# Four stages in one program per engine, with work drawn over the two seams that were left

**Profile.** How to read it: one execution, slowest core, us unless ns; L and a number is a source line. 1 busy time by engine, 2 the same in 40 slices (tenths; PEclk the granted TensorE clock), 3 DMA queues, 4 the chain that set the end, 5 groups by cost and what they waited for, 6 DMA issues and landing times. The chain is left out here.

```text
span 2537.9 us, 46611 instructions
## 1 busy us (share of the span) xinstructions
PE 2427.8 (96%) x14544; PEld 2107.4 (83%) x14544; DVE 1911.5 (75%) x3637; ACT 1673.3 (66%) x2887; POOL 1496.3 (59%) x1519
## 2 busy tenths in 40 slices
PE   7999899999999999999999999999999689959999
PEld 7888778888888888888888888888888589848888
DVE  4777677878878788787887878878788676736665
ACT  2455577878878777787877878878778533323333
POOL 2233377787677876878768777777776344412221
PEclk9999999999999999999999999999999899969999
DMA  3322531222212222122221222212221244321111
GB/s 131 142 99 91 176 115 42 84 77 81 92 42 83 80 77 92 42 83 83 75 91 42 83 83 75 91 42 88 78 75 51 87 164 153 100 89 34 50 50 42
DMA packets 128666, 212.73 MB, mean 84 GB/s; under 512 B 7652, under 2 KB 90776, under 8 KB 119960
## 3 DMA queue, kind: packets, MB, share of 16 engines
q1 hardware_dynamic: 128536, 211.36, 25.8%
HBM read 112.77 MB, written 48.23 MB: 63 GB/s over the span
## 5 line engine op out<-in xcount | busy, mean ns | idle before, releaser
L1295 DVE TENSOR_REDUCE a_nmax<-a_sc 128x1 f32<-128x1024 f32 x512 | 626.8, 1224 | 256.6 <-PE a_sc L1374 248.4
L1223 POOL TENSOR_SCALAR a_pr<-a_pr,a_rden 128x1024 f32<-128x1024 f32 x512 | 576.2, 1126 | 274.3 <-DVE a_rden L1300 204.0
L1147 ACT ACTIVATE a_pT<-a_tr 128x512 fp32r<-128x512 f32 x1024 | 559.9, 596 | 209.4 <-PE a_tr L1386 203.4
L1306 DVE TENSOR_TENSOR a_pT<-a_tr,a_pT 128x512 fp32r<-128x512 f32 x1024 | 650.4, 677 | 16.3 <-ACT a_pT L1147 16.3
L1410 PE MATMUL a_ov<-a_pT,a_v_s 128*128 128x512 f32 x2048 | 598.8, 414 | 2.4 <-DVE a_half L1286 1.4
L1153 ACT ACTIVATE a_pr<-a_sc,a_nmax 128x1024 f32<-128x1024 f32 x512 | 573.9, 1121 | 32.9 <-DVE a_nmax L1295 29.5
L1374 PE MATMUL a_sc<-a_k_s,a_q_s 128*128 128x512 f32 x2048 | 555.0, 393 | 8.1 <-DMA a_k_s<-a_k_s 7.8
L1386 PEld LDWEIGHTS a_tr<-f_ident,a_pr 128*128 128x128 f32 x4096 | 473.9, 140 | 91.5 <-DVE a_pT L1306 18.4
L1386 PE MATMUL a_tr<-f_ident,a_pr 128*128 128x128 f32 x4096 | 537.7, 273 | 8.6 <-DVE a_pT L1306 8.5
L1374 PEld LDWEIGHTS a_sc<-a_k_s,a_q_s 128*128 128x128 f32 x2048 | 380.9, 188 | 89.4 <-DMA a_k_s<-a_k_s 8.0
L1410 PEld LDWEIGHTS a_ov<-a_pT,a_v_s 128*128 128x128 f32 x2048 | 346.3, 189 | 53.2 <-issue 4.9
(11 more groups left out here) (221 smaller groups left out, 3216.6 us busy)
## 6 DMA issues: line engine op xcount, KB each, us to landing
a_z_s<-zT SPq DMA_DIRECT2D x32, 1024.0 KB, 7.4
a_k_s<-a_k_s SPq DMA_DIRECT2D x64, 512.0 KB, 5.6
a_wqk_s<-w_split SPq DMA_DIRECT2D x64, 256.0 KB, 3.1
a_v_s<-a_v_b SPq DMA_DIRECT2D x16, 1024.0 KB, 4.6
att<-a_ao SPq DMA_DIRECT2D x32, 512.0 KB, 2.9
m_att_in<-att SPq DMA_DIRECT2D x16, 1024.0 KB, 5.4
a_wv_s<-w_split SPq DMA_DIRECT2D x17, 512.0 KB, 3.8
zT<-f_zT SPq DMA_DIRECT2D x8, 1024.0 KB, 3.9
```

The source lines that it names most:

```text
L1147: act.activation(pT[:, (u // 4) % 2, 0, 4 * part:4 * part + 4, (u % 4) * P:(u % 4 + 1) * P], tr[:, part].rearrange("p (t q) -> p t q", t=4 ...
L1223: pool.tensor_scalar(pr[:, k % NP], pr[:, k % NP], rden[:, k % NP:k % NP + 1], 1.0, ALU.mult, ALU.mult).then_inc(s["normed"], 1)
L1295: dve.tensor_reduce(nmax[:, k % NP:k % NP + 1], sc[:, k % 2], AX.X, ALU.max, negate=True).then_inc(s["negmax"], 1)
L1306: dve.tensor_tensor(to[:, 1], tr[:, part].rearrange("p (t q) -> p t q", t=4), to[:, 0].bitcast(F32), ALU.subtract).then_inc(s["tr_lo"], 1)
```

**Old kernel.**

- median of 3 runs: 2539.2 us (2539.13 to 2540.71)
- the profiled execution, its time: 2539.88 us
- its span: 2537.9 us
- granted TensorE clock, mean: 0.983 of full speed
- TensorE busy: 2427.8 us (96%)
- VectorE (DVE) busy: 1911.5 us (75%)
- ScalarE (ACT) busy: 1673.3 us (66%)
- GpSimd (POOL) busy: 1496.3 us (59%)
- TensorE busy and its clock, 1980 to 2000 us: 19.25 of 20 us, 1.00
- 2000 to 2020 us (attention ends): 8.09 of 20 us, 0.81
- 2020 to 2040 us (MLP's loads and splits): 6.08 of 20 us, 0.50
- 2240 to 2260 us (MLP ends): 6.80 of 20 us, 0.67
- 2260 to 2280 us (last FFN's loads, splits, gates): 10.98 of 20 us, 0.59
- 2300 to 2340 us: 39.80 of 40 us, 1.00

**Computes.**

```python
x = x + 0.5 * ffn(layernorm(x))        # gate: sigmoid, top 2 of 8 experts; plus one shared expert; exact gelu
x = x + attn(layernorm(x))             # below
x = x + 0.5 * ffn(layernorm(x))        # the same weights as the first

def attn(x):                           # 4 batches x 1024 tokens, 16 heads of 64
    q, k, v = (ln_c(x) @ W_c + b_c for c in "qkv")
    p = softmax(q @ k.T / 16 + mask)
    h = (p @ v) @ Wo + bo + x
    return gelu_tanh(ln_m(h) @ W1 + b1) @ W2 + b2 + h
```

**Modification.** All four stages become one program per engine. Each stage is now a set of functions, and the last FFN calls the MLP, which calls the attention, which calls the first FFN; each is given a dictionary of functions of the next stage (`ahead`) that it calls at set points of its own last steps. Tiles are laid out at fixed places, so that the next stage's tiles stand beside those that are still in use. The first FFN stores its split weights, and the last FFN loads them back in place of loading and splitting again. The core of the diff, with the change of indentation left out:

```diff
 # FFN, SyncE
+        def keep_weights():
+            sp.wait_ge(s["w1_lo"], 1)
+            sp.dma_start(kept["w1"], w1p[:].bitcast(F32)).then_inc(s["kept"], 16)
+            sp.dma_start(kept["sel"], sel[:].bitcast(F32)).then_inc(s["kept"], 16)
+            sp.wait_ge(s["w2_lo"], 1)
+            sp.dma_start(kept["w2"], w2p[:].bitcast(F32)).then_inc(s["kept"], 16)
+
+        def weights_back():
+            sp.wait_ge(whole.ffn_sems["kept"], 48)
+            sp.dma_start(w1p[:].bitcast(F32), kept["w1"]).then_inc(s["w1_back"], 16)
+            sp.dma_start(sel[:].bitcast(F32), kept["sel"]).then_inc(s["w1_back"], 16)
+
+        def second_back():
+            sp.dma_start(w2p[:].bitcast(F32), kept["w2"]).then_inc(s["w2_back"], 16)
+            sp.wait_ge(s["xn"], 1)
+            sp.dma_start(xin[:, 1], rows_of(src, 1)).then_inc(s["x_in"], 16)
+
+        def rows_ahead():
+            sp.dma_start(xin[:, 0], rows_of(src, 0)).then_inc(s["x_in"], 16)
...
+        if tail:
+            first_loads()
+        else:
+            whole.mlp["sync"](sp, dict(weights=weights_back, second=second_back, rows=rows_ahead))
             body(0, 0)
...
             body(1, 1)
+        if tail:
+            keep_weights()
             with sp.Fori(0, (NB - 4) // 2) as it:
...
 # the other engines of the last FFN
+            whole.mlp["scalar"](act, dict(xt_hi=lambda: xt_hi(0, 0)))
+            whole.mlp["gpsimd"](pool, dict(pad=pad, x_rstd=lambda: x_rstd(0), expneg=lambda: expneg(0)))
+            whole.mlp["vector"](dve, dict(x_stats=lambda: x_stats(0, 0), x_norm=lambda: x_norm(0, 0, True),
+                                          xt_lo=lambda: xt_lo(0, 0), neg_logits=lambda: neg_logits(0), gates=gates_ahead))
+            whole.mlp["tensor"](pe, dict(transposes=lambda: transposes(0, xn, s["xn"], s["xT_ps"]), logits=lambda: logits(0, 0)))
+            pe.wait_ge(s["w1_back"], 32)
...
 # attention: its last iterations
+                if last:
+                    ahead["rows"]()
                 store(it - 1, 1, it * 2)
...
+                ahead["loads"]()
                 store(it, 0, it * 2 + 1)
                 if ends(it):
+                    ahead["values"]()
                     return
...
+                if last and k < 2:
+                    ahead["att_hi"](k)
...
+                if ends(it) and k >= STEPS:
+                    ahead["weights"](k - STEPS)
...
+                if ends(it) and k == STEPS + 6:
+                    ahead["b1"]()
+                if last and 2 < k < 5:
+                    ahead["att_lo"](k - 3)
...
+                if ends(it) and k == STEPS + 4:
+                    ahead["b1"](pj)
...
 # MLP, SyncE
+        def first_loads():
+            sp.dma_start(w1_in[:], w["w1m"]).then_inc(s["w_in"], 16)
...
+            sp.wait_ge(a["att_out"], 16 * PAIRS)
+            sp.wait_ge(a["wv_in"], 16 * (B * PAIRS // 2 + 1))
+            load_att(0, 0)
+
+        def second_loads():
+            sp.wait_ge(a["pv"], PAIRS * B * 4 - 4)
+            load_att(0, 1)
+
+        def row_loads():
+            sp.wait_ge(a["sc"], B * H * S // P)
             sp.dma_start(xin[:, 0], rows_of(x1, 0)).then_inc(s["x_in"], 16)
...
+        whole.att["sync"](sp, dict(loads=first_loads, values=second_loads, rows=row_loads))
+        sp.wait_ge(s["w_ready"], 3)
+        ahead["weights"]()
...
+            if isinstance(i, int) and i == NB - 2:
+                sp.wait_ge(s["att_lo"], NB * 2)
+                sp.wait_ge(s["res_out"], 16 + 16 * 2)
+                ahead["rows"]()
...
+            if isinstance(i, int) and i == NB - 1:
+                sp.wait_ge(s["proj"], NB)
+                ahead["second"]()
...
 # MLP, GpSimd: the splits of wo, w2 and w1, called by the attention at its last steps
+        def weights(n):
+            half = PAIRS // 2
+            if n == 1:
+                pool.wait_ge(s["w_in"], 16 * NW)
+                pool.wait_ge(a["sc"], B * H * S // P - S // P * 2)
+            if n in (1, 2):
+                g = slice((n - 1) * half, n * half)
+                pool.tensor_scalar(wo[:, 0, g], wo_in[:, g], 1.0, 1.0, ALU.mult, ALU.mult).then_inc(s["w_hi"], 1)
...
 # MLP, TensorE
+            if isinstance(i, int) and i == NB - 1:
+                pe.wait_ge(s["h"], NB)
+                ahead["transposes"]()
             if has(i):
                 pe.wait_ge(s["hn"], i + 1)
...
+            if isinstance(i, int) and i == NB - 1:
+                ahead["logits"]()
```

More of the change, by code:

```diff
@@ L208, in ffn_phase @@
[L208 to L237, removed]
+        ln = m.sb("ln", [P, 3, DC, 2], room=rooms.small)
+        c_in = m.sb("c_in", [P, 3, PAIRS], room=rooms.small)
+        zst6 = m.sb("zst6", [P, NT, 6], room=rooms.small)
+        zmv = m.sb("zmv", [P, NT, 2], room=rooms.small)
+        zrs = m.sb("zrs", [P, NT], room=rooms.small)
+        zshift = m.sb("zshift", [P, NT], room=rooms.small)
@@ new lines, in ffn_phase @@
+        HID_BANK, GBC_BANK, ACC_BANK, AUX_BANK = 0, 2, 4, 6
+    else:
+        rooms.small.at = kept["small"]
+        rooms.tail.skip(4)
+        rooms.first.skip(16)
+        ident, b2s, mhalf, b1, gwp = (kept[x] for x in ("ident", "b2s", "mhalf", "b1", "gwp"))
+        rsc, iota, ebase = (kept[x] for x in ("rsc", "iota", "ebase"))
+        w1p = m.sb("w1p", [P, 2, DC * NE * HID], F32R, room=rooms.loads)
+        w2p = m.sb("w2p", [P, 2, NE * D], F32R, room=rooms.wide)
+        xres = m.sb("xres", [P, NT, D], room=rooms.wide)
+        res = m.sb("res", [P, NT, D], room=rooms.wide)
+        sel = m.sb("sel", [P, E * P], F32R, room=rooms.tail)
+        gpad = m.sb("gpad", [P, NT, P], room=rooms.tail)
+        xin = m.sb("xin", [P, 2, NT, D], room=rooms.xin)
+        xT = m.sb("xT", [P, 2, DC, 2, BT], F32R, room=rooms.rows)
+        xn = m.sb("xn", [P, NT, D], room=rooms.second)
+        gst = m.sb("gst", [P, 2, BT], F32R, room=rooms.second)
+        hp = m.sb("hp", [P, 3, 2, BT], F32R, room=rooms.first)
+        act_out = m.sb("act_out", [P, 3, BT], room=rooms.first)
+        gated = m.sb("gated", [P, 3, BT], room=rooms.first)
+        HID_BANK, GBC_BANK, ACC_BANK, AUX_BANK = 2, 0, 6, 4
@@ L272, in store_rows @@
[L272 to L305, removed]
@@ L472, in body, with pad @@
[L472 to L480 removed]
+            pool.memset(ebase[:], E_NUM)
+        def pad():
+            pool.memset(gpad[:], 0.0).then_inc(s["padded"], 1)
+            pool.wait_ge(s["padded"], 1)
+            pool.memset(gpad[:, :, 3 * E:3 * E + 2], 1.0).then_inc(s["padded"], 1)
+            pool.wait_ge(s["padded"], 2)
@@ L481, in _, with body @@
+        def body(i, par, first, last):
+            if not last:
+                x_rstd(i + 1)
+            if tail and not first:
+                z_rstds(i - 1, 0)
+            if not last:
+                expneg(i + 1)
+            if tail and not first:
+                z_rstds(i - 1, 1)
+        if tail:
+            first_fills()
+            pad()
             x_rstd(0)
             expneg(0)
-            over_blocks(pool, body)
-            if tail:
-                WHOLE[-1].rest["z_rstds"] = lambda which: z_rstds(NB - 1, which)
@@ new lines, in on_vector, with gates_ahead, body @@
+        else:
+            def gates_ahead():
+                dve.wait_ge(s["padded"], 2)
+                choices(0)
+                gates(0)
+            whole.mlp["vector"](dve, dict(x_stats=lambda: x_stats(0, 0), x_norm=lambda: x_norm(0, 0, True),
+                                          xt_lo=lambda: xt_lo(0, 0), neg_logits=lambda: neg_logits(0), gates=gates_ahead))
+        def body(i, par, first, last):
+            for e in range(NE):
+                if not shared(e):
+                    gating(i, e)
+                if e == 1 and not first:
+                    result(i - 1)
+                if e > 0:
+                    lo(i, e - 1)
+                elif not first:
+                    lo(i - 1, NE - 1)
+                if e == 0:
+                    gate_stack(i, par)
+                if not last:
+                    if e == 0:
+                        x_stats(i + 1, 1 - par)
+                    if e == 1:
+                        x_norm(i + 1, 1 - par, False)
+                    if e == 2:
+                        xt_lo(i + 1, 1 - par)
+                    if e == 4:
+                        neg_logits(i + 1)
+                if tail and not first:
+                    if e == 3:
+                        z_stats(i - 1)
+                    if e == 5:
+                        zz_stats(i - 1)
+                if not last:
+                    if e == 7:
+                        choices(i + 1)
+                    if e == 8:
+                        gates(i + 1)
+                if tail and not first and e == 8:
+                    for c in range(DC):
+                        zt_lo(i - 1, c, aux[:, c])
+                if tail and first and e == 0:
+                    qkv_bias()
+                if tail and first and e == 2:
+                    dve.wait_ge(s["qkv_in"], 80)
```

(333 more changed lines are left out.)

2153 lines of the change are left out of this document (948 added, 1205 removed).

**After the run.** Faster: a run takes 2.2% less time than it did.

| | before | after |
|---|---|---|
| median | 2539.95 us (4 runs, 2539.13 to 2541.38) | 2484.32 us (4 runs, 2480.43 to 2486.44) |
| the profiled execution, its span | 2537.9 us | 2478.6 us |
| mean granted TensorE clock | 0.983 | 0.996 |
| TensorE busy | 2427.8 us | 2415.1 us |
| span less TensorE busy | 110.1 us | 63.5 us |

The ratio is 0.9781, 95% interval 0.9767 to 0.9795: the kernel is 2.2% faster, 55.6 us by the medians. The profiled execution of after is the one of 2480.43 us, the fastest of the four, so the two traces differ by 59.3 us. Of these, 46.6 us are time in which TensorE stood still, and 12.7 us are the same 14544 matmuls taking less, at a higher clock.

The account below looks back on a forecast made before the run. TensorE sets the pace inside stages and stands still at the two seams, where the change acts. 2539 - 24 - 32 + 3 = 2486 us, shaded to 2488 us for small stalls; range 2474 to 2507.

Parts of the forecast that it names:

- First seam: Attention's last matmuls to MLP's first projection: 28 - 5 - 1 = 22 us gained, plus about 2 us of clock.
- 2 us from the clock: MLP's first projection no longer runs at a reduced clock (0.50 in 2020 to 2040), about 2 us gained.
- the 5 us: Attention ends 5 us later, as two ACT and two DVE splits go into its last steps, where DVE is nearly full.
- Second seam: MLP's last matmuls to last FFN's third expert: 33 us and 3 us of clock, less 4 us, gives 32 us.
- 3 us of clock: On both sides of the seam between MLP and last FFN, 3 us gained from the clock.
- The term of the transposes: Transposes and logits of the last FFN, put into the MLP, cost 4 us.
- Late rows: 5.2 MB of split weights stored in first stage, loaded in MLP: about 20 us of queue each way, mostly hidden; 3 us lost.
- The way to a slower kernel: Queue waits of some 20 us in both stages, falling clock, attention splits costing 20 us: about 2546 us; chance of slower 0.03.

**Why the prediction was right in its main steps, and where it was off.**

The forecast was 2488 us (2474 to 2507); measured were 2484.3 us, 55.6 us less than before.

**The cause.** At two places, between attention and MLP and between MLP and last FFN, TensorE stood still while the next stage's weights and rows were loaded, split and gated. That work is now done inside the stage before, beside its matmuls. With both groups of calls put back behind their stages, and the single program, the tile layout and the stored weights kept, the kernel took 2538.95 us, 0.9994 of the kernel before (0.9985 to 1.0004). So the drawing ahead carries the gain, and single program, tile layout and stored weights together bring nothing net that can be measured. What each of the three brings alone is not shown: that run lost 3.2 us up to the end of the MLP against the kernel before and won 4.2 us at the second seam, where the loaded split weights take two large splits off VectorE. With only the first seam put back it took 2512.1 us, with only the second 2511.8 us.

**First seam: 24 us forecast.** The step was: 28 us of gap, less 5 us by which the attention ends later, less 1, and 2 us from the clock. The gap closed entirely, the attention ended 5.1 us later, and VectorE's first row sum in the MLP came 25.4 us earlier. That the 5 us came out is partly luck. They were put down to two ACT and two DVE splits in attention steps where DVE is nearly full. DVE's two splits ran beside matmuls and cost nothing. ACT's held the last chain by 1.3 us (DVE waits 1.53 us for ACT where it waited 0.84 before), and the last 16 matmuls behind the longer wait took 1.6 us more. The rest stands before that chain, and 1.7 us of it is a term that the forecast did not have: the 16 matmuls for the MLP's bias, now run by the attention, where TensorE was busy without a gap.

**Second seam: 32 us forecast.** The step was: 37.3 us between the MLP's last matmuls and the third expert's become about 4, which is 33; 3 us of clock; less 4 us for transposes and logits put into the MLP's last block. The 37.3 us became 4.3. The transposes and logits are put between the second last block's output matmuls and the last block's hidden layer, and made that stretch 1.8 us longer (4.25 instead of 2.45 us), not 4: TensorE waited there 1.57 us for VectorE before, and waits 0.70 us now. The clock gave about the 3 us: the MLP's last two groups of output matmuls took 13.5 us together instead of 16.2, and 0.6 us more came behind the third expert. The seam gave 34.6 us in the profiled execution. The term of the transposes was mis-sized by 2.2 us, which is most of the 2.6 us by which the seam's sum was short.

**Late rows: 3 us forecast**, for 5.2 MB of split weights that are stored in the first stage and loaded in the MLP. They cost about 1 us. The MLP's second row sum lost 2.1 us of the lead: VectorE waits 1.48 us for GpSimd's sum on the z rows, and GpSimd had waited 6.3 us for their load, a wait that the kernel before does not have inside the MLP. The load was issued at 2027.43, behind the weights and the third block's attention rows, so that the queue is the likely reason. At the third row sum the 2 us were made good. From the first row sum to the last, 0.8 us stay lost, and the first FFN ended 0.4 us later.

**The way to a slower kernel** that the forecast named (2546 us: 20 us of waits for the queue in each of two stages, and 20 us from splits in full attention steps) did not happen. The attention ended 5.1 us later, and the loads of 2.9 MB went out at 2022.64, beside the first projection, when the second block's attention rows had landed already.

**What was not foreseen** is the difference between the traces' 59.3 us and the medians' 55.6. The other three executions of after took 2484 to 2486 us and have no trace. In all four runs that put calls back, one pair of splits on VectorE near the MLP's end was held up by GpSimd for 1.7 to 2.2 us, and in the one with the first seam put back this cost 4.3 us; in the profiled execution of after it was not. A loss of that size would fit the slower executions of after, but that they have it is not shown.

**What to carry to other kernels.**

Look at each seam between stages in its own stretch: a kernel that is 96% busy on TensorE had 49.0 of its 110.1 us of standstill in two gaps (24.4 us in the 28.0, 24.6 us in the 37.3). Follow the chain that ends last through the seam before moving anything: here it went through first rows, logits, a slow power and the gates, and loading the weights early left the gap at 32.9 us instead of 33.1 without it. Merging programs is the means for such moves; without them it brought nothing that can be measured. And look at what TensorE does where small matmuls are put: 3.0 us of transposes and logits put where it waited for VectorE cost 1.8 us, while 1.84 us of bias matmuls put where it was busy without a gap cost 1.7 us.

**What the runs showed of the hardware.**

**VectorE and GpSimd hold each other up, but not for the whole of every instruction.** The same pair of splits (two instructions, 1.29 us in the profiled execution of after; one alone takes 0.69 us) took 3.44 us in the run with the first seam put back. Its timeline:

```profile
2219.28 3.44 DVE L1853 TENSOR_TENSOR m_hid_s<-m_act_out,m_hid_s 128x512 fp32r<-128x512 f32 x2 [0.66 <-ACT m_hid_s L1736]
2219.49 2.68 POOL L1835 TENSOR_TENSOR m_xin<-m_xin,m_h 128x1024 f32<-128x1024 f32 x1
...
2222.77 8.12 PE L1968 MATMUL m_acc<-m_w,m_hid_s 128*128 128x256 f32 x48 [4.77 <-DVE m_hid_s L1853]
```

VectorE ends 0.55 us after GpSimd does (2222.72 and 2222.17). A second split adds 0.60 us to a pair (1.29 less 0.69), so this fits a second split that starts about when GpSimd's sum is over. The same 0.55 us stand in the run with both seams put back and in the one with only rows and gates late. In the run with the second seam put back GpSimd's sum began 0.50 us ahead of the pair, and the pair ended 1.16 us after it, which fits both splits behind the sum. TensorE waits 4.77 us instead of 2.62 us for it, and the matmuls behind the longer wait take 8.12 us instead of 6.03 us. In the profiled execution of after GpSimd's sum came 0.8 us after the last split's start, and hit the normalisation of the next rows (3.46 us, while the next such one, at 2198.23, took 1.37), which nobody waited for.

The Trainium skill, page "SBUF — State Buffer", section "Who interferes with whom", says that VectorE and GpSimd share one pair of ports, that this is "an exclusive lock", and that a VectorE instruction with two inputs in SBUF wants it as well. For GpSimd's sum the trace agrees, with the 0.55 and 1.16 us above. For its power it does not go so far: in the profiled execution of after the power runs from 2205.94 to 2211.38, and a split like those above, with both inputs in SBUF, starts inside it and takes its usual 0.69 us:

```profile
2209.56 0.69 DVE L1846 TENSOR_TENSOR m_hid_s<-m_act_out,m_hid_s 128x512 fp32r<-128x512 f32 x1 [2.55 <-ACT m_hid_s L1733]
```

Which part of the power keeps VectorE out, if any, is not shown.

VectorE can delay the power, though. The first power of the last FFN in the kernel before and in the run with both seams put back (by tile; min/median/max ns):

```profile
L469 POOL TENSOR_TENSOR g_nl<-g_ebase,g_nl x8: 5427/5428/7673, 2269.3 to 2489.5; 128x32 f32<-128x32 f32 x8
```
```profile
L535 POOL TENSOR_TENSOR g_nl<-f_ebase,g_nl x8: 5427/5430/5432, 2270.5 to 2487.8; 128x32 f32<-128x32 f32 x8
```

```profile
2269.15 2.55 DVE L646 TENSOR_TENSOR g_w2p<-g_w_in,g_w2p 128x2304 fp32r<-128x2304 f32 x1
```

Before, this VectorE split of weights ran from 2269.15 to 2271.70; the power ended at 2276.98, which is 5.28 us after that, about its usual 5.43. In the runs that load the split weights no power takes over 5.45 us. That is the 2.2 us which the stored weights do save at this seam.

**A seam costs more than its gap.** With the second seam put back, its 8 transposes after a wait of 13 us took 1.97 us, where those of the changed kernel took 1.04 us. TensorE's busy time of before, 12.7 us longer for the same matmuls, shows the sum of such stretches: the granted clock was 0.55 over the first gap of before and 0.60 over the second, between its two levels of 1.2 and 2.4 GHz (0.50 and 1.00), and 1.00 away from the seams, as from 2300 to 2340.
